# Eight-wide self attention: the row maxima taken through their split, turn and send in two halves of eight heads

### What is the reference?

```python
Q, K, V = (heads(WQ), heads(WK), heads(WV))     # (B, 16, 512, 8)
score = jnp.einsum('bhqd,bhkd->bhqk', Q, K) / jnp.sqrt(jnp.asarray(D_K, x.dtype))
score = score + mask
score = score - jnp.max(score, axis=-1, keepdims=True)
score = jnp.exp(score)
score = score / jnp.sum(score, axis=-1, keepdims=True)
out = jnp.einsum('bhqk,bhkd->bhqd', score, V)
```

### What was edited?

The heads are taken in two halves. The maxima of heads 0 to 7 are split once their 32 scores have been read, turned in a slot of the ring that lies ten slots later (two stacks and eight scores), copied and sent while the maxima of heads 8 to 15 are still being taken. Those of heads 8 to 15 are split, turned, copied and sent after the ring, while the second pass already runs on the first eight heads. The second pass starts when the first rows have landed and all scores have been read, and waits for the last rows at its matmul 32. In the plan it starts at the end of the ring and no longer 5 us behind it. There are twelve sends of 4 KB instead of six of 8 KB in each attention, two turns, two copies and two chains of split operations, each on half the elements.

```diff
--- before.py
+++ after.py
@@ -430,12 +430,19 @@
             ring += [("stack", 2 * i), ("stack", 2 * i + 1)]
         if i >= 1:
             ring += [("score", u) for u in range(2 * TJ * (i - 1), 2 * TJ * i)]
+        if i == HEADS8 // 4 + 1:
+            ring.append(("turn", 0))
+    follow = {"stack": "copy", "score": "max", "turn": "rows"}
     for n, (kind, u) in enumerate(ring):
-        plan.append((T1 + D1 * n, kind, u))
-        plan.append((T1 + D1 * n + 1.0, "copy" if kind == "stack" else "max", u))
+        at = T1 + D1 * n
+        plan += [(at, kind, u), (at + 1.0, follow[kind], u)]
+        if (kind, u) == ("score", HEADS8 * TJ // 2 - 1):
+            plan.append((at + 1.0, "split", 0))
+        if kind == "turn":
+            plan.append((at + 1.6, "spread", 0))
     end = T1 + D1 * len(ring) + 1.0
-    plan += [(end, "split", 0), (end + 1.5, "turn", 0), (end + 2.2, "rows", 0), (end + 2.8, "spread", 0)]
-    T2 = end + 5.0
+    T2 = end
+    plan += [(end, "split", 1), (end + 1.9, "turn", 1), (end + 2.6, "rows", 1), (end + 3.2, "spread", 1)]
     n_st = HEADS8 * KC
     for n in range(n_st):
         plan.append((T2 + D2 * n, "st", n))
@@ -459,11 +466,11 @@
     slot = {step: n for n, step in enumerate(ring)}
     x, x_ready, xT_ready = s.x, s.x_ready, s.xT_ready
     (qk_projected, v_projected, qk_biased, rotated, rope_chain, roped, keys_split, queries_split, v_ready, ring_ready, stacks_copied,
-     scores_read, chain, max_split, max_turned, max_copied, max_rows, st_ready, exp_done, exp_masked, pv_done, out_copied, out_turned,
+     scores_read, chain, max_split, max_turned, max_copied, first_rows, last_rows, st_ready, exp_done, exp_masked, pv_done, out_copied, out_turned,
      att_ready, att_turned, attT_ready, branch_ready) = s.signals(
         qk_projected=2, v_projected=1 if wv is not None else 0, qk_biased=2, rotated=2 if rope else 0, rope_chain=4 if rope else 0,
-        roped=2 if rope else 0, keys_split=4, queries_split=4, v_ready=1, ring_ready=len(ring), stacks_copied=H, scores_read=H * TJ,
-        chain=6 + G, max_split=1, max_turned=1, max_copied=1, max_rows=16 * 6, st_ready=H * KC, exp_done=H * KC,
+        roped=2 if rope else 0, keys_split=4, queries_split=4, v_ready=1, ring_ready=len(ring) - 1, stacks_copied=H, scores_read=H * TJ,
+        chain=12 + G, max_split=2, max_turned=2, max_copied=2, first_rows=16 * 6, last_rows=16 * 6, st_ready=H * KC, exp_done=H * KC,
         exp_masked=H * KC if causal else 0, pv_done=G * KC, out_copied=G, out_turned=G, att_ready=G,
         att_turned=1 if wo is not None else 0, attT_ready=1 if wo is not None else 0, branch_ready=1 if wo is not None else 0)
 
@@ -478,8 +485,8 @@
     KS = s.tile("KS", [P, H // 2, T], BF16)
     mx = s.tile("mx", [P, TJ, H])
     nm16 = s.tile("nm16", [P, TJ, H], BF16)
-    nm = s.tile("nm", [P, TJ, 2, 3, H // 2])
-    nmT = s.tile("nmT", [3 * H, T], BF16)
+    nm = s.tile("nm", [P, 2, TJ, 2, 3, H // 4])
+    nmT = s.tile("nmT", [3 * H // 2, 2, T], BF16)
     rden = s.tile("rden", [P, TJ, 4])
     junk = rest
     attT, oT = qk[:, 0, :], qk[:, 1, :]
@@ -492,9 +499,17 @@
 
         return c * P if causal else 0
 
+    counted = {step: n + 1 for n, step in enumerate(step for step in ring if step[0] != "turn")}
+
+    def turn_bank(u):
+
+        return bank[slot[("turn", 0)] % 4] if u == 0 else bank[3]
+
     def freed(n):
 
         kind, u = ring[n]
+        if kind == "turn":
+            return max_copied(u + 1)
         return stacks_copied(u + 1) if kind == "stack" else scores_read(u + 1)
 
     def tensor(pe):
@@ -523,7 +538,7 @@
         pe.wait_ge(*v_ready(1))
         for t, kind, u in plan:
             yield t
-            if kind in ("stack", "score"):
+            if (kind, u) in slot:
                 n = slot[(kind, u)]
                 if n >= 4:
                     pe.wait_ge(*freed(n - 4))
@@ -540,15 +555,18 @@
                 pe.matmul(bank[n % 4][:, 0:n_keys], QS[half(h), h // 2, j * P:(j + 1) * P], KS[half(h), h // 2, 0:n_keys],
                           start=True, stop=True, tile_position=(64 * (h % 2), 0)).then_inc(ring_ready.sem, 1)
             elif kind == "turn":
-                pe.wait_ge(*max_split(1))
+                pe.wait_ge(*max_split(u + 1))
                 for j in range(TJ):
-                    mm = pe.transpose(bank[3][0:3 * H, j * P:(j + 1) * P], nm[:, j].rearrange("p o w g -> p (o w g)"), s.w["ident"][:])
+                    mm = pe.transpose(turn_bank(u)[0:3 * H // 2, j * P:(j + 1) * P], nm[:, u, j].rearrange("p o w g -> p (o w g)"), s.w["ident"][:])
                 mm.then_inc(max_turned.sem, 1)
             elif kind == "st":
                 g, c, i = ST[u]
                 h = 4 * g + i
                 if u == 0:
-                    pe.wait_ge(*max_rows(96))
+                    pe.wait_ge(*first_rows(96))
+                    pe.wait_ge(*scores_read(H * TJ))
+                if h == H // 2 and c == 0:
+                    pe.wait_ge(*last_rows(96))
                 if u >= 3:
                     pe.wait_ge(*exp_done(u - 2))
                 pe.matmul(bank[u % 3][:, q0_of(c):T], KS[half(h), h // 2, c * P:(c + 1) * P], QS[half(h), h // 2, q0_of(c):T],
@@ -557,7 +575,7 @@
                 g, c = u // KC, u % KC
                 pe.wait_ge(*(exp_masked if causal else exp_done)(4 * u + 4))
                 if u == 0:
-                    pe.wait_ge(*max_copied(1))
+                    pe.wait_ge(*max_copied(2))
                 if c == 0 and g >= 1:
                     pe.wait_ge(*att_ready(g))
                 for i in range(4):
@@ -585,12 +603,12 @@
         for t, kind, u in plan:
             yield t
             if kind == "spread":
-                sp.wait_ge(*max_copied(1))
+                sp.wait_ge(*max_copied(u + 1))
                 for o in range(2):
                     for w in range(3):
                         row = 64 * o + 6 * HD8 + w
-                        at = 24 * o + 8 * w
-                        sp.dma_start(QS[row:row + 1, :, :], nmT[at:at + 8, :]).then_inc(max_rows.sem, 16)
+                        at = 12 * o + 4 * w
+                        sp.dma_start(QS[row:row + 1, 4 * u:4 * u + 4, :], nmT[at:at + 4, u, :]).then_inc((first_rows, last_rows)[u].sem, 16)
 
     def scalar(a):
         for q, bias in ((1, bk), (0, bq)):
@@ -614,14 +632,14 @@
             if kind == "copy":
                 i, q = u // 2, 1 - u % 2
                 n = slot[("stack", u)]
-                a.wait_ge(*ring_ready(n + 1))
+                a.wait_ge(*ring_ready(counted[("stack", u)]))
                 if q == 1:
                     a.activation(KS[:, i, :], bank[n % 4][:], ACT.Identity, bias=s.w["maxrows"][:, 0:1]).then_inc(stacks_copied.sem, 1)
                 else:
                     a.copy(QS[:, i, :], bank[n % 4][:]).then_inc(stacks_copied.sem, 1)
             elif kind == "rows":
-                a.wait_ge(*max_turned(1))
-                a.copy(nmT[:], bank[3][0:3 * H, :]).then_inc(max_copied.sem, 1)
+                a.wait_ge(*max_turned(u + 1))
+                a.copy(nmT[:, u, :], turn_bank(u)[0:3 * H // 2, :]).then_inc(max_copied.sem, 1)
             elif kind == "exp":
                 g, c, i = ST[u]
                 a.wait_ge(*st_ready(u + 1))
@@ -682,7 +700,7 @@
             if kind == "max":
                 h, j = scores[u]
                 n = slot[("score", u)]
-                v.wait_ge(*ring_ready(n + 1))
+                v.wait_ge(*ring_ready(counted[("score", u)]))
                 if causal:
                     w = (j + 1) * P
                     if u >= 2:
@@ -693,13 +711,15 @@
                     v.tensor_reduce(mx[:, j, h:h + 1], bank[n % 4][:], AX_X, ALU.max).then_inc(scores_read.sem, 1)
             elif kind == "split":
                 by_parity = lambda t_: t_.rearrange("p j (g o) -> p j o g", o=2)
-                v.wait_ge(*scores_read(H * TJ))
-                link(v.tensor_scalar(mx[:], mx[:], -1.0, None, ALU.mult))
+                v.wait_ge(*scores_read(H * TJ // 2 * (u + 1)))
+                heads = slice(H // 2 * u, H // 2 * (u + 1))
+                m, m16 = mx[:, :, heads], nm16[:, :, heads]
+                link(v.tensor_scalar(m, m, -1.0, None, ALU.mult))
                 for w in range(3):
-                    link(v.tensor_copy(nm16[:], mx[:]))
-                    ins = v.tensor_copy(nm[:, :, :, w, :], by_parity(nm16[:]))
+                    link(v.tensor_copy(m16, m))
+                    ins = v.tensor_copy(nm[:, u, :, :, w, :], by_parity(m16))
                     if w < 2:
-                        link(v.tensor_tensor(mx[:], mx[:], nm16[:], ALU.subtract))
+                        link(v.tensor_tensor(m, m, m16, ALU.subtract))
                 ins.then_inc(max_split.sem, 1)
             elif kind == "att":
                 v.wait_ge(*out_turned(u + 1))
```

### What does the profiler show before the change?

One profiled execution on the slowest core, in us unless ns is written; L12 is line 12 of the kernel. 1 busy time (PEld: TensorE's weight loads), 2 busy tenths in 40 slices (PEclk: granted clock), 3 DMA queues, 4 the chain that ended last, 5 costly groups with the idle time before them and its releaser, 6 DMA issues.

```text
span 3236.6 us, 40934 instructions
## 1 busy us (share of the span) xinstructions
PE 2707.3 (84%) x14113; PEld 1360.4 (42%) x14113; DVE 1746.4 (54%) x4755; ACT 1371.0 (42%) x3192; POOL 602.4 (19%) x849
## 2 busy tenths in 40 slices
PE   6788998879987887888878888997899788878885
PEld 2233335334544674234422333352345446732353
DVE  5435437545654687624564434475356548775154
ACT  2445632453324442564334556224532344335741
POOL 1220001220102673000012200002201137610000
PEclk9899998888878999878769988998798789988777
DMA  4000000000000000000100000000001000000000
GB/s 166 2 1 1 1 1 25 26 2 20 28 19 1 1 27 27 1 1 31 37 8 2 1 1 1 1 25 26 1 20 33 13 1 1 27 27 1 1 1 7
DMA packets 16431, 49.70 MB, mean 15 GB/s; under 512 B 1761, under 2 KB 8801, under 8 KB 14434
## 3 DMA queue, kind: packets, MB, share of 16 engines
q1 hardware_dynamic: 15650, 45.79, 4.1%
q10 hardware_dynamic: 576, 1.29, 0.1%
HBM read 45.43 MB, written 1.05 MB: 14 GB/s over the span
## 4 chain that ended last, share of the span: by engine, by line
PE 64%; DVE 17%; ACT 9%; issue 6%; POOL 1%; SPq 1%; DMA 1%; ACTq 0%; DVEq 0%; POOLq 0%
PE psum L564 5%; PE psum L2135 4%; PE psum L975 4%; PE psum L534 3%; PE psum L986 3%; PE psum L554 3%; DVE floor_s L2234 3%; PE psum L1510 2%; ACT PT_s L630 2%; PE psum L1340 2%; PE psum L1802 2%; PE psum L959 2%; PE psum L726 2%; PE psum L801 2%; PE psum L1788 2%
## 5 line engine op out<-in xcount | busy, mean ns | idle before, releaser
L630 ACT ACTIVATE PT_s<-psum 128x512 f32<-128x512 f32 (+3 forms) x768 | 342.2, 498 | 245.9 <-PE psum L554 243.3
L396 POOL TENSOR_SCALAR ve<-mv 128x4 f32<-128x4 f32 x48 | 13.5, 281 | 1657.9 <-DVE mv L386 1657.7
L690 DVE CUSTOM_DVE_ANT_0 rest_s<-psum,packed_early 128x128 f32<-128x128 f32 (+3 forms) x512 | 226.6, 487 | 168.3 <-PE psum L540 166.6
L2161 POOL TENSOR_TENSOR buffer<-sim_s 128x1024 f32<-128x1024 f32 x128 | 272.1, 2141 | 169.8 <-ACT above_s L2194 83.9
L554 PE MATMUL psum<-QS_s,KS_s 64*128 64x512 bf16 (+3 forms) x768 | 199.1, 362 | 54.0 <-DMA QS_s<-nmT_s 37.2
L540 PE MATMUL psum<-KS_s,QS_s 64*128 64x512 bf16 (+3 forms) x768 | 185.6, 358 | 51.0 <-DVE mx_s L693 25.5
L564 PE MATMUL psum<-PT_s,vaug 128*9 128x512 f32 (+3 forms) x1536 | 180.5, 545 | 47.3 <-POOL PT_s L663 28.7
L663 POOL TENSOR_SCALAR_AFFINE_SELECT PT_s<-PT_s 128x128 f32<-128x128 f32 x512 | 145.2, 294 | 386.3 <-ACT PT_s L630 381.6
L693 DVE TENSOR_REDUCE mx_s<-psum 128x1 f32<-128x512 f32 x256 | 160.6, 682 | 83.8 <-PE psum L540 83.4
L1023 ACT ACTIVATE PT_s<-psum 128x512 f32<-128x512 f32 (+1 forms) x224 | 121.1, 592 | 167.5 <-PE psum L977 167.3
L2194 ACT ACTIVATE above_s<-buffer,below_s 128x1024 f32<-128x1024 f32 x128 | 145.2, 1149 | 100.0 <-POOL buffer L2161 63.3
(11 more groups left out here) (446 smaller groups left out, 5340.2 us busy)
## 6 DMA issues: line engine op xcount, KB each, us to landing
buffer<-packed_experts SPq DMA_DIRECT2D x36, 384.0 KB, 3.4
buffer<-packed_moe SPq DMA_DIRECT2D x4, 2048.0 KB, 8.1
buffer<-packed_cross SPq DMA_DIRECT2D x4, 2048.0 KB, 8.7
buffer<-packed_product SPq DMA_DIRECT2D x4, 1024.0 KB, 4.9
packed_early<-packed_early SPq DMA_DIRECT2D x1, 2654.5 KB
raw_s<-packed_setup SPq DMA_DIRECT2D x1, 1840.0 KB, 7.2
packed_late<-packed_late ACTq DMA_DIRECT2D x4, 314.0 KB, 3.7
QS_s<-nmT_s SPq DMA_DIRECT2D x72, 8.0 KB
```

Of the source, the lines that this page charges most:

```text
L630: a.activation(PT[:, u // 4 % 2, i, q0_of(c):T], bank[u % 3][:, q0_of(c):T], ACT.Exp, scale=scale).then_inc(exp_done.sem, 1)
L690: v.tensor_tensor_reduce(junk[:, u % 2, 0:w], bank[n % 4][:, 0:w], s.w["causal"][:, T - w:T], 1.0, -3e38, ALU.add, ALU.max, mx[:, j, h:h + ...
L2161: g.tensor_tensor(fs[:, n % 2], m[:, 0, :].unsqueeze(2).to_broadcast([P, NK, NK]), m[:, 1, :].unsqueeze(1).to_broadcast([P, NK, NK]), ALU. ...
```

### What were the times without the change?

| | before |
|---|---|
| time, median of 3 runs | 3243.41 us (3238.71 to 3255.12) |
| the profiled execution | 3238.3 us, span 3236.6 us |
| PE busy | 2707.3 us (84% of the span) |
| DVE busy | 1746.4 us (54%) |
| ACT busy | 1371.0 us (42%) |
| POOL busy | 602.4 us (19%) |
| mean granted TensorE clock | 0.869 of full speed |
| sends of the maxima, `QS<-nmT` | 72 DMAs of 8.0 KB |

### What was predicted before the run?

The prediction took the serial path from last maximum to exponent stage, in one in-order TensorE queue serving two batches, as the bound. Savings of 37.2 and some 11 us, less added 10, 6 and 3, gave 29 off: 3210 us, between 3180 and 3238.

### Did it help?

Change in run time: -1.2%.

The changed kernel takes 3200.3 us (median, 3197.43 to 3208.96), the kernel before 3241.06 us over the same set of runs: a ratio of 0.9875, with a 95% interval of 0.9852 to 0.9897. That is 41 us less, and 29 to 33 us had been forecast.

What follows compares the result with a forecast made beforehand.

Steps and rivals of the forecast that it cites:

- What bounds the place: Between last maximum and exponent stage's first matmul: one in-order TensorE queue serves two batches, path serial, 75.08 to 84.23 us.
- The sends, 37.2 us: Before the exponent stage: TensorE's idle time for the row-maxima DMAs, in all twelve attentions, counted as wholly gone, 37.2 us.
- The split, 11 us: Before the turn: of 28.9 us TensorE idle, the split's own 1.9 us in six cases goes, some 11 us.
- The added work, 19 us: Per attention: second turn some 10 us in all, second chain of VectorE operations some 6, ScalarE copy some 3.
- The sum: Whole kernel: 48 us saved less the added work gives 29 us off, slightly more from the other batch's shorter stalls.
- The other side: Split inside the ring and early second turn stall both batches 5 us per attention: 60 against 48 us, 3255 us; slower 0.08.

### Why was the prediction right, and where two of its terms were not?

The main cause of the gain is that TensorE no longer waits for the DMAs that put the row maxima into the queries. With the maxima handled in two halves but the second pass of the attention still waiting for all rows, the kernel took 3237.12 us, as much as the kernel before (3238.62 us). When the same kernel waited for the rows of the last eight heads only at matmul 32, it took 3202.69 us. One wait differs, and it is worth 34.4 us. The time follows the granted clock, which differs between these runs; single executions at one clock of 0.871 took 3236.02 us and 3204.01 us, 32 us apart.

- **What bounds the place.** The prediction said that one in-order TensorE queue serves two batches, and that the path from the last maximum over split, turn, copy and sends to the second pass is serial. That held: in the last attention, which has no mask, TensorE had done the other batch's projections that stand ahead of the second pass and stood 3.47 us until the sends had landed, and in the changed kernel the second pass starts there 1.37 us behind the last score.

- **The sends, 37.2 us.** The prediction counted all of TensorE's wait for the sends in the twelve attentions as gone. It is gone: no row of the waits names a send after the change, and the late wait for the last rows, taken alone, is worth the 34.4 us. The price comes from twelve stalls of 2 to 6 us, not from bytes. The six sends of 8 KB took 4.13 us to issue in the first attention, six of 4 KB take 3.67 us, so smaller sends alone would have saved little; the wait with the halves but nothing hidden was still 31.0 us. The Trainium skill, "DMA: Bandwidth & Descriptors", section "Anatomy of one DMA — SWDGE (gpsimd) path", gives a transfer a fixed part of about 2.0 us that size doesn't change; that is for another issuing path than the SP queue here, and the trace before agrees in size: the last of the six began to issue at about 82.27 us (4.13 us from 78.77, less one issue of 0.635 us), and the matmul that it released started 1.96 us later, at 84.23 us.

- **The split, 11 us: mis-sized.** The prediction took 11 us of TensorE's 28.9 us of waiting for the split as the split's own, saved by starting the second pass ahead of the second turn. Nothing was saved. In the changed kernel the second pass waits 22.5 us for maxima (16.6 and 5.9) and the turn 10.2 us for the split, 32.7 us against 28.9 us. The split's own part was read rightly, but it didn't go: it moved to the second turn, which stands only a few matmuls behind the start of the second pass. In the first attention before, TensorE stood 5.26 us ahead of the turn, 3.3 us of it until the last maximum and 1.9 us for the split. In the changed kernel it stood 2.94 us for the last maximum, ran three matmuls in 1.01 us and stood 1.67 us for the split. With the second turn put back ahead of the second pass the turn waited 39.9 us, and the kernel took 3190.26 us beside 3192.62 us of the changed kernel on the same chip.

- **The added work, 19 us: mis-sized.** The prediction charged 10 us for the second turn, 6 us for the second chain of VectorE operations and 3 us for a copy of ScalarE. (Its 6 us don't follow from its own terms: half of 1.5 us in each of twelve attentions is 9 us.) The busy times grew about as said (TensorE's turns by 8.5 us, from 10.8 to 19.3 us; VectorE by 12.9 us; ScalarE by 2.9 us), but the kernel with the halves and nothing hidden took 1.5 us less than the kernel before, an interval of 7 us less to 5 us more. Its granted clock was higher, 0.8685 against 0.866; by the estimate at the end of this section that is 6 us, so at one clock the halves cost some 4 us, and not 19 us. A delay that the prediction didn't name is among this cost: SP issues the first sends ahead of the other stream's first loads, and the ring of the first attention ends 7.8 us later. How much of that is left at the end of the launch isn't shown. VectorE's extra operations hardly held up the ring: TensorE's wait there for maxima, ahead of scores and stacks together, was 53.4 us before, 55.6 us with the halves and nothing hidden, and 51.8 us in the changed kernel. That half-size operations cost nearly the full price did show: a cast of 64 elements a partition takes 195 ns, one of 32 takes 182 ns (medians). The Trainium skill, "VectorE: DVE Perf Modes", section "The TRN2 errata — SBUF-src ops pay a fixed extra latency per instruction", says that VectorE operations that read SBUF run slower by a fixed cost per instruction; these rows agree in that half the elements save little.

- **The sum.** 48 us off and 19 us on made 29 us. The runs say, by their medians, 34.4 us off for the sends, nothing for the split and nothing measurable for the added work. That the forecast of 29 to 33 us came near the measured 41 us is in part luck: a gain of 11 us that wasn't there and a cost of 19 us that was mostly not paid cancel in part.

- **The other side.** The prediction's way to a slower kernel, stalls of 5 us in each attention from a split inside the ring and an early second turn, did not come about: the second turn's waits are at most 2.1 us each, in six of the twelve. (Its sum set 60 us against the 48 us and left out the 19 us of added work.)

A rival was that the earlier place of the second pass in the plan packs the batches more tightly. Alone, with the second pass moved forward in the kernel before, TensorE's wait for the sends grew from 37.2 to 68.2 us and the kernel took 3245.42 us against 3238.62 us. Alone, then, it gains nothing. Once the sends are out of the way it may be worth something: the halves with the late wait at the old place took 3202 to 3204 us at a clock of 0.871 and 0.872, the changed kernel on another chip 3191.15 to 3192.62 us at 0.871. That is some 12 us, but no run has the two on one chip, and their ratios to the kernel before on their own chips are alike (0.9865 and 0.987).

What stays open is a part of the size, since the clock moves with the runs. Leaving the sends out of the kernel before took 48.5 us off, 11 us more than the wait for them, at a granted clock of 0.873 to 0.879 against 0.861 to 0.871. Over 19 executions the kernel before took 3228.3 us at 0.871 and 3251.0 us at 0.861, 22.7 us for 0.010, so an estimate of 19 us of the 48.5 goes with the clock (0.0085 between the medians). The same estimate puts 8 us of the 34.4 us on the clock (0.872 against 0.8685), and 11 us of the 45 us that the changed kernel gained where it was run again (3192.62 us at 0.871 against 3237.97 us at 0.866). Executions at the same clock still scatter: at 0.867 the kernel before took 3231.88 to 3240.4 us, so differences of a few microseconds are not shown.

Part of the higher clock is the change's own doing. In four of the attentions TensorE ran at 0.95 to 1.00 in the 5 us that end with the stall for the sends, and at 0.50 to 0.72 in the 3 us behind it (from 157.18, 1389.29, 1752.74 and 2986.37 us on). In the same four attentions of the changed kernel, without the stall, it had 1.00 in the first 10 us of the second pass. So the estimate, which takes the whole clock difference off, can take off too much; how much of the mean clock the stalls account for, no run here shows.

### What carries over to other kernels?

When a small result must travel through several engines and a DMA before the next stage can begin, split the data so that the first part travels during the previous stage and the last during the next one: twelve stalls of 2 to 6 us were worth 34 us, and the doubled small operations cost little, by an estimate 4 us. Count a wait as saved only if every later instruction that needs the same result has enough work ahead of it; here the split's wait only moved to the second turn. A send that is issued earlier also holds back the loads behind it in the same queue: look at what it displaces. Pulling the later stage forward in the order without shortening its inputs makes the wait longer, since less independent work is left to fill it.

### What did the runs show of the hardware?

A stall of TensorE can cost clock as well as time: with 3.47 us of waiting for a send between them, six projections took 2.74 us at a granted clock of 1.00 and the next two 2.07 us at 0.50.

The time of one and the same kernel follows the granted TensorE clock closely: over 19 executions of the kernel before it ran from 3228.3 us at 0.871 to 3251.0 us at 0.861. The changed kernel did the same: 3191.15 us at 0.871 and 3206.02 us at 0.866. A clock difference of 0.005 is thus worth some 11 to 15 us, more than most terms that a prediction argues about. Such terms are better read from the waits of the trace, or from executions at the same clock, than from medians alone; and before busy and idle times of two traces are set against each other, their counts of records have to agree.
